# Ranking and attention of a graph network joined into one stage, with edge masks kept in DRAM

## The chip, the core and the metric
The kernel runs on one core of a Trainium2 chip. The metric is device time in microseconds from start to end of one execution: 4072.16 us before the change, the median of 3 runs (4068.31 to 4073.03).

## What is computed
A network of four layers over a graph of 3125 nodes (128 features) and 100000 edges, sorted by destination. Each layer's result is added to its input and normalised. The first layer is three hops of a normalised adjacency product, the second is the attention that the change is about, the third and fourth are a weighted and a typed neighbour sum. The second layer, cut from the reference:

```
h = (x @ W).reshape(N, H, C)                      # H = 4 heads, C = 32
ei = concat(edge_index, loops); row, col = ei     # row: the node, col: its neighbour
e = leaky_relu(h[row] . a_i + h[col] . a_j, 0.2)
mask = per head: the TOP_K = 8 largest e of each row (ties in order of the edges)
alpha = softmax of the kept e over each row
out = elu(segment_sum(alpha * h[col], row))
```

Within a row the own term is the same for all edges and the leaky ReLU is monotone, so the largest e are the neighbours with the largest score h[col] . a_j.

## The kernel before
Nodes are cut into 25 tiles of 128 (NP = 3200). Engines are given their work in stages: each `with g.phase()` is a block with semaphores of its own and ends in a barrier; GpSimd, which issues the indirect transfers (a gather or scatter of 128 rows by one instruction), also resets its queue between stages (L95 to L103).

**Counting edges** (`add_and_turn`, L405). `adj` is a 3200x3200 bf16 matrix of edge counts in SBUF. Edges come in 261 groups of 384. For each group DVE makes six one-hot instructions (`hot_key` L464, `hot_low` L466), PE multiplies them and adds the old counts (L515, L520), and ScalarE puts the sum into a window of 18 columns in each tile (L536). When the last group that touches tile column t has been put (`LAST_GROUP[t]`, one tile for every 10.7 groups), PE turns the blocks (t, i) and (i, t) in pieces of five (L486, L489), and ScalarE (L540) and DVE (L452, in `put_down`) write them back swapped. So `adj` ends up turned, and the column block t holds the unturned counts only until the swap. The kernel has another path for graphs that don't fit the windows (`in_windows`); it isn't taken here.

**Hops** (`propagate`, L811) use `adj` on PE. **Projection** (`project`, L948) writes, for each head, a table of 3200 rows of 33 numbers (32 features and the neighbour score) to DRAM, and the scores by head.

**Ranking** (`rank`, L1061). For each head DVE compares the broadcast scores with those of one tile of nodes at a time, in two halves of 13 and 12 tiles (L1154 to L1165); PE sums the comparisons to ranks (L1180); ScalarE turns them into codes, 16 x rank + 15 in 16 bits (L1193). GpSimd takes the diagonal of the code blocks (L1104), ScalarE sums it to each node's own rank (L1200, L1206), and GpSimd scatters the head's table to DRAM in the order of ranks, one indirect transfer for a tile (L1113). The first half's scatters run beside the second half's comparison. Codes of all four heads stay in SBUF.

**Attention** (`attend`, L1211) loops over tiles, with the four heads inside. PE turns a tile of `adj` back (L1259), DVE makes its mask, -min(count, 8) as a 16-bit pattern (L1315), and for each head ANDs it with the codes (L1319) and takes the eight largest (L1322): high bits are the rank, the low four give the number of parallel edges. GpSimd gathers eight ranked rows for each (L1274), and DVE and ScalarE compute the softmax, the weighted sum, ELU and the norm of the tile (`combine`, L1327). Search runs one tile ahead of combine. All engines' orders are written out in the code; each instruction waits on semaphore counts.

The lines that matter below: counting L464, L466, L452, L536; ranking L1104, L1113, L1154 to L1165; attention L1274, L1319, L1322.

## Time and profile before
| | us |
|---|---|
| median of 3 runs | 4072.16 |
| lowest, highest | 4068.31, 4073.03 |
| the profiled execution, its own time | 4076.23 |
| its span, first to last instruction | 4074.5 |
| granted TensorE clock, mean | 0.688 of full |

Busy over the span: PE 49%, DVE 60%, ScalarE 16%, GpSimd (POOL) 55%. The profile gives, for slices or stretches of the span, the busy time of each engine; for groups of instructions by line, their busy time, mean length and what ended the idle time ahead of them; and a timeline. Rows of the timeline begin with the start in us and the length in us; "idle before" stands in brackets with what released the engine. An engine's share of the whole span says little here, as stages have different limits: each is to be read by itself.

### The profile page before, as it was taken

The page shows a single profiled execution, that of the slowest core. Times are in us where ns is not written, and L with a number is a line of the kernel's source. Part 1 is how long each engine was busy: PE and PEld are TensorE (multiplying, and loading weights), DVE is VectorE, ACT ScalarE, POOL GpSimd, SP SyncE. Part 2 cuts the span into 40 slices and gives each one's busy share as a digit, 9 for nine tenths or more (in the row PEclk, how much of TensorE's full clock was granted, in tenths as well). Part 3 has the DMA queues.
Part 4 walks back from the last instruction along what each step waited for, and adds up shares of the span by engine and source line. Part 5 has one row for each costly group of instructions (what it writes and reads, how often), then busy time and mean ns, then how long its engine had stood idle before and what let it go on. Part 6 is the DMA issues. An engine that isn't in the chain of part 4 may idle for free. (4 is left out here: it accounts for less than half of the span.)

```text
span 4074.5 us, 50873 instructions
## 1 busy us (share of the span) xinstructions
PE 1999.8 (49%) x10800; PEld 1319.2 (32%) x10815; DVE 2429.3 (60%) x6949; ACT 632.7 (16%) x1447; POOL 2258.0 (55%) x2188
## 2 busy tenths in 40 slices
PE   3788799646610000000000199999744444444447
PEld 1344455412110000000000066666533333333336
DVE  7999543379967677767767487878432222222223
ACT  3455800001200010000001022222110000000001
POOL 2000000027667777777777277777447777777770
PEclk9999899889855555555555588998655555555558
DMA  0000000341101111111111122122111211111121
GB/s 13 1 2 2 16 0 16 40 49 26 32 11 15 15 15 15 15 15 16 15 15 15 41 53 53 53 53 53 36 49 52 53 52 53 52 53 52 53 52 39
DMA packets 130598, 128.53 MB, mean 32 GB/s; under 512 B 61868, under 2 KB 108336, under 8 KB 130416
## 3 DMA queue, kind: packets, MB, share of 16 engines
q0 software_dynamic: 67776, 95.16, 10.3%
q1 hardware_dynamic: 62260, 31.49, 3.9%
q8 instruction: 51, 0.84, 0.1%
q14 instruction: 127, 1.04, 0.1%
q10 hardware_dynamic: 384, 0.00, 0.0%
HBM read 116.56 MB, written 9.95 MB: 31 GB/s over the span
## 5 line engine op out<-in xcount | busy, mean ns | idle before, releaser
L1274 POOL DMA_INDIRECT rows<-ranked_rows,where x800 | 868.5, 1086 | 267.1 <-issue 243.5
L1413 POOL DMA_INDIRECT rows<-x,spot x783 | 740.4, 946 | 308.8 <-issue 171.0
L1456 PE MATMUL sums<-hot,rows 128*128 128x144 f32 x1566 | 465.1, 470 | 536.0 <-DMA rows<-x,spot 531.8
L1456 PEld LDWEIGHTS sums<-hot,rows 128*128 128x128 f32 x1566 | 381.3, 328 | 619.7 <-DVE hot L1429 334.0
L1259 PE MATMUL edges<-identb,adj 128*128 128x128 bf16 x625 | 83.5, 285 | 915.5 <-DVE mask L1315 880.4
L1546 POOL DMA_INDIRECT rows<-x,spot x435 | 417.6, 960 | 178.3 <-issue 128.9
L1438 DVE TENSOR_TENSOR by_type<-by_type,sums 128x144 f32 x261 | 79.5, 305 | 712.9 <-PE sums L1456 712.9
L987 POOL MEMSET a_diag<- 128x8 f32 x1 | 0.1, 104 | 713.4 <-POOLq L103 713.4
L1259 PEld LDWEIGHTS edges<-identb,adj 128*128 (+1 forms) x625 | 64.9, 106 | 934.4 <-issue 879.2
L1322 DVE MAX8 best<-key 128x8 uint32<-128x3200 uint16 x100 | 349.5, 3495 | 14.7 <-DVE key L1319 3.5
L866 PE MATMUL acc<-hop_parts,adj 128*128 128x384 bf16 x1875 | 312.0, 330 | 25.2 <-DVE hop_parts L709 25.2
L1591 DVE TENSOR_SCALAR hot_low<-keys_row,low,weight_part 128x128 bf16<-128x128 int16 x1044 | 276.2, 339 | 0.0
L464 DVE TENSOR_SCALAR hot_key<-keys_row,key 128x450 bf16<-128x450 int16 x783 | 261.8, 334 | 1.6 <-PEq L103 1.2
L1180 PE MATMUL rank<-below,ones 128*128 128x512 bf16 (+1 forms) x686 | 176.6, 374 | 133.9 <-DVE below L1165 113.9
L866 PEld LDWEIGHTS acc<-hop_parts,adj 128*128 x1875 | 185.1, 99 | 151.8 <-issue 33.0
L1664 PE MATMUL count<-hot_key,hot_low 128*128 128x450 bf16 x1044 | 222.2, 358 | 13.5 <-DVE hot_low L1591 11.8
L515 PE MATMUL count<-hot_key,hot_low 128*128 128x450 bf16 x783 | 192.8, 354 | 59.5 <-issue 33.1
L1429 DVE TENSOR_SCALAR hot<-keys_row,typed 128x144 f32<-128x144 int16 x783 | 180.1, 294 | 24.0 <-issue 18.0
L466 DVE TENSOR_SCALAR hot_low<-keys_row,low 128x128 bf16<-128x128 int16 x783 | 193.6, 247 | 0.1
L1403 ACT COPY spot<-source 128x3 uint32 x261 | 49.9, 194 | 899.9 <-PE sums L1456 899.9
L1319 DVE TENSOR_TENSOR key<-code,mask 128x3200 uint16<-128x3200 uint16 x100 | 182.6, 1826 | 3.4
L536 ACT CAST adj<-count 128x450 f32 x261 | 145.8, 559 | 170.5 <-PE count L520 168.5
(248 smaller groups left out, 3345.1 us busy)
## 6 DMA issues: line engine op xcount, KB each, us to landing
rows<-x,spot POOLq DMA_INDIRECT x1218, 2.5
rows<-ranked_rows,where POOLq DMA_INDIRECT x800, 2.4
score<-neighbour_scores SPq DMA_DIRECT2D x4, 832.0 KB, 5.3
rows<-x SPq DMA_DIRECT2D x10, 320.0 KB, 5.3
score<-neighbour_scores SPq DMA_DIRECT2D x4, 768.0 KB, 4.1
head_rows<-rows SPq DMA_DIRECT2D x4, 412.5 KB
rows<-head_rows SPq DMA_DIRECT2D x4, 412.5 KB, 4.7
x<-hop_parts SPq DMA_DIRECT2D x5, 320.0 KB, 2.6
```

The lines of the kernel that those rows point to most:

```text
L464: nc.vector.tensor_scalar(hot_key[:, b, c, :], g.keys_row[:, 0:KEYS], key[:, n, c:c + 1], None, ALU.is_equal)
L466: ins = nc.vector.tensor_scalar(hot_low[:, b, c, :], g.keys_row[:, 0:P], low[:, n, c:c + 1], None, ALU.is_equal)
L515: nc.tensor.matmul(count[b][:, 0:KEYS], hot_low[:, b, c, :], hot_key[:, b, c, :], start=(c == 0), stop=False)
L866: ins = nc.tensor.matmul(acc[b][:, :], adj[:, k, ds((i * UN + b) * P, P)], h[hop % 2][:, k, :], start=(k == 0), stop=(k == TILES - 1))
L1274: pool.indirect_dma_start(rows[:, b, j, :], None, att.ranked[h], bass.IndirectOffsetOnAxis(ap=where[:, b, j:j + 1], axis=0))\
L1319: step(nc.vector.tensor_tensor(key[:, :], code[:, h, :], mask[:, :].bitcast(U16), ALU.bitwise_and), norm.tick)
L1322: step(nc.vector.max(best[:, b, at], key[:, :]), norm.tick)
L1413: pool.indirect_dma_start(rows[:, b, c, :], None, x, bass.IndirectOffsetOnAxis(ap=spot[:, b, c:c + 1], axis=0))\
L1456: ins = nc.tensor.matmul(sums[b % UN][:, :], rows[:, b, c, :], hot[:, b % UN, c, :], start=(c == 0), stop=(c == CHUNKS - 1))
L1546: pool.indirect_dma_start(rows[:, j, c, :], None, x, bass.IndirectOffsetOnAxis(ap=spot[:, j, c:c + 1], axis=0))\
L1591: ins = nc.vector.tensor_scalar(hot_low[:, j % PLACES, c, part, :], g.keys_row[:, 0:P], cols["low"][:, ds(i * BATCH + j, 1), c], weight_pa ...
L1664: ins = nc.tensor.matmul(count[j % 2][:, :], hot_low[:, j % PLACES, c, part, :], hot_key[:, j % PLACES, c, :], start=(c == 0 and part == 0 ...
```

## The change
Masks are made while edges are counted. GpSimd computes the mask of the column block t from `adj` once its last group is put, ahead of the swap, into one of two buffers; SyncE stores it to a DRAM matrix `edge_masks` (3200x3200 int16) as runs of 128 columns. DVE waits for it before its first copy over tile t, and ScalarE before its last. `make_masks` does the same on the path that isn't taken. `rank` and `attend` become `rank_and_attend`, with the head outermost: DVE compares head h, searches its 25 tiles and then combines head h-1 in batches of five tiles; the mask of a tile is loaded by row from DRAM for each head (100 loads, a ring of six) and ANDed in place; GpSimd gathers head h's rows, takes head h+1's diagonals after tiles 17 and 21, and scatters head h+1's rows after head h's gathers. Normalisation is done in batches of five tiles after the last head. The loops are unrolled; `adj` is freed before the projection.

```diff
 def add_and_turn(g, adj, low, key, deg):      # GpSimd, after its two memsets
+            for t in range(TILES):
+                pool.wait_ge(put, LAST_GROUP[t] + 1)
+                if t >= 2:
+                    pool.wait_ge(mask_out[t % 2], t // 2 * 16)
+                pool.tensor_scalar(mask[:, t % 2, :, :], adj[:, :, t * P:(t + 1) * P], float(TOPK), -1.0,
+                                   ALU.min, ALU.mult).then_inc(masked, 1)
+
+        @block.sync
+        def _(sp):
+            for t in range(TILES):
+                sp.wait_ge(masked, t + 1)
+                sp.dma_start(g.masks[:, t * P:(t + 1) * P].rearrange("(k p) c -> p k c", p=P),
+                             mask[:, t % 2, :, :]).then_inc(mask_out[t % 2], 16)
+            for b in range(2):
+                sp.wait_ge(mask_out[b], (TILES - b + 1) // 2 * 16)
             def put_down(n):
                 for m, t, a, b in by_group.get(n, []):
+                    if a == 0:
+                        dve.wait_ge(masked, t + 1)
                     dve.wait_ge(turned, m + 1)
...
                 for m, t, a, e in by_group.get(n, []):
                     act.wait_ge(turned, m + 1)
+                    if e == t + 1:
+                        act.wait_ge(masked, t + 1)
                     nc.scalar.copy(adj[:, t, a * P:e * P], across[m % 2][:, 0:(e - a) * P]).then_inc(across_put, 1)
...
+def rank_and_attend(g, att, x1, x2):
...
+            for k in range(2):                              # GpSimd
+                diagonals(0, k)
+                scatter(0, k)
             for h in range(HEADS):
+                if h >= 1:
+                    for k in range(2):
+                        scatter(h, k)
+                pool.wait_ge(scattered, 16 * TILES * (h + 1))
+                for t in range(TILES):
+                    if h >= 2 and t % PIECE == 0:
+                        pool.wait_ge(used, (h - 2) * BATCHED + t // PIECE + 1)
+                    pool.wait_ge(found, h * TILES + t + 1)
+                    pool.sem_inc(pool_tick, 1)
+                    for k in range(TOPK):
+                        pool.indirect_dma_start(rows[:, h % 2, t, k, :], None, att.ranked[h],
+                                                bass.IndirectOffsetOnAxis(ap=where[:, h, t, k:k + 1], axis=0))\
+                            .then_inc(gathered[t // PIECE], 16)
+                    if h + 1 < HEADS and t in DIAGONAL_AFTER:
+                        diagonals(h + 1, DIAGONAL_AFTER.index(t))
...
+            def load_mask(h, t):                            # SyncE
+                n = h * TILES + t
+                if n >= RING:
+                    sp.wait_ge(found, n - RING + 1)
+                sp.dma_start(key[:, n % RING, :], g.masks[t * P:(t + 1) * P, :]).then_inc(mask_in[n % RING], 16)
...
+            def search(h, t):                               # DVE
...
+                row = key[:, n % RING, :].bitcast(U16)
+                nc.vector.tensor_tensor(row, code[:, h % 2, :], row, ALU.bitwise_and).then_inc(keyed, 1)
+                dve.wait_ge(keyed, n + 1)
+                step(nc.vector.max(best[:, h, t, :], row))
+                nc.vector.tensor_scalar(where[:, h, t, :], best[:, h, t, :], 4, None, ALU.arith_shift_right)\
+                    .then_inc(found, 1)
...
+            for h in range(HEADS):
+                compare(h)
+                for t in range(TILES):
+                    search(h, t)
+                if h >= 1:
+                    for q in range(BATCHED):
+                        combine(h - 1, q)
+            for q in range(BATCHED):
+                combine(HEADS - 1, q)
+                finish(q)
...
+            def take_ranks(h):                              # ScalarE
                 for k, (lo, hi) in enumerate(HALF):
                     act.wait_ge(summed, (2 * h + k + 1) * TILES)
...
                     ins.then_inc(coded, 1)
+                for k, (lo, hi) in enumerate(HALF):
                     for a, b in PIECES[k]:
...
```

`diagonals(h, k)` and `scatter(h, k)` hold the old code of GpSimd for one half, `combine` and `finish` the old `combine` for five tiles of one head and the rest of it.

## Rows read from the trace of the kernel before

**Rows 1.** The page: busy tenths of DVE and POOL in 40 slices of the span

```profile
DVE  7999543379967677767767487878432222222223
POOL 2000000027667777777777277777447777777770
```

**Rows 2.** Three stretches: length, busy PE, PEld, DVE, ACT, POOL; PEclk, DMA share, GB/s

```profile
60.00:410.00 350.00, 288.16 (x2098) 134.31 (x2098) 344.57 (x1626) 180.33 (x325) 0.16 (x2) 1.00 0.01 2
845.00:1112.00 267.00, 176.43 (x686) 53.74 (x700) 265.32 (x484) 41.23 (x208) 169.02 (x109) 0.95 0.13 32
1158.00:2270.00 1112.00, 73.35 (x550) 57.24 (x550) 789.02 (x904) 81.56 (x120) 867.74 (x800) 0.50 0.11 15
```

**Rows 3.** Groups of indirect transfers: gathers; scatters from 888 to 1112 us; a later stage's gathers

```profile
L1274 POOL DMA_INDIRECT rows<-ranked_rows,where x800 | 868.5, 1086 | 267.1 <-issue 243.5 <-DVE where L1323 23.5
...
L1113 POOL DMA_INDIRECT ranked_rows<-rows,own_rank x88 | 136.1, 1547 | 34.6 <-issue 24.7 <-ACT own_rank L1206 9.9
...
L1546 POOL DMA_INDIRECT rows<-x,spot x435 | 417.6, 960 | 178.3 <-issue 128.9 <-ACT spot L1509 49.4
```

**Rows 4.** Timeline: the last gather, and the first instruction of the next stage

```profile
2269.78 0.94 POOL L1274 DMA_INDIRECT rows<-ranked_rows,where  x1 [0.30 <-issue]
...
2285.36 2.73 DVE L1835 MEMSET weighted<- 128x3200 uint32 x1 [4.59 <-PEq L103]
```

**Rows 5.** Timeline of POOL in ranking: selects on blocks of 640

```profile
912.36 16.53 POOL L1104 TENSOR_SCALAR_AFFINE_SELECT diagonal<-code 128x640 int16<-128x640 int16 x1 [4.29 <-ACT code L1193]
930.56 0.75 POOL L1104 TENSOR_SCALAR_AFFINE_SELECT diagonal<-code 128x640 int16<-128x640 int16 x1 [1.67 <-ACT diagonal L1200]
```

**Rows 6.** Groups of POOL's elementwise instructions, shapes apart

```profile
L178 POOL MEMSET adj<- 128x20000 f32 x1 | 16.8, 16755 | 0.0
...
L1095 POOL TENSOR_SCALAR_AFFINE_SELECT later<-later 128x128 bf16<-128x128 bf16 x1 | 0.3, 292 | 0.1
```

**Rows 7.** Timeline of edge counting: a tile's last put, then its first copy down

```profile
206.90 0.54 ACT L536 CAST adj<-count 128x450 f32 x1 [0.61 <-PE count L520]
...
208.73 0.49 DVE L452 COPY adj<-down 128x640 bf16<-128x640 bf16 x1
```

**Rows 8.** DVE's comparison of 128 columns: beside that select's end, and as a group

```profile
928.13 0.84 DVE L1161 TENSOR_SCALAR below<-score,their_scores 128x128 bf16<-128x128 f32 x1
...
L1161 DVE TENSOR_SCALAR below<-score,their_scores 128x128 bf16<-128x128 f32 x8 | 2.8, 348 | 0.0
```

**Rows 9.** Groups of DVE's one-hot instructions in edge counting

```profile
L464 DVE TENSOR_SCALAR hot_key<-keys_row,key 128x450 bf16<-128x450 int16 x783 | 261.8, 334 | 1.6 <-PEq L103 1.2 <-PE count L520 0.2
...
L466 DVE TENSOR_SCALAR hot_low<-keys_row,low 128x128 bf16<-128x128 int16 x783 | 193.6, 247 | 0.1
```

**Rows 10.** End of edge counting; stores of head_rows, their issue, and stretches after it

```profile
422.23 0.18 DVE L475 COPY out_deg<-deg_ps 128x25 f32<-128x25 f32 x1 [1.95 <-PE deg_ps L500]
...
L979 SPq DMA_DIRECT2D head_rows<-rows x4: 366/5488/9010, 801.3 to 812.8; - x4
...
835.00:840.00 5.00, 0.00 (x0) 0.00 (x0) 0.00 (x0) 0.00 (x0) 0.00 (x0) 0.50 0.11 6
```

**Rows 11.** Timeline of ranking: first comparison, last half's first diagonal, last scatter, first gather

```profile
844.83 0.35 DVE L1154 SCALAR_TENSOR_TENSOR below<-score,their_scores,later 128x128 bf16<-128x128 f32 x1 [42.71 <-DMA score<-neighbour_scores]
...
1113.82 0.75 POOL L1104 TENSOR_SCALAR_AFFINE_SELECT diagonal<-code 128x640 int16<-128x640 int16 x1 [1.44 <-ACT code L1193]
...
1134.24 0.96 POOL L1113 DMA_INDIRECT ranked_rows<-rows,own_rank  x1 [0.30 <-issue]
...
1158.75 1.86 POOL L1274 DMA_INDIRECT rows<-ranked_rows,where  x1 [23.55 <-DVE where L1323]
```

**Rows 12.** Timeline of attention: one search, and the gather beside its AND

```profile
1169.57 1.83 DVE L1319 TENSOR_TENSOR key<-code,mask 128x3200 uint16<-128x3200 uint16 x1
1170.43 1.78 POOL L1274 DMA_INDIRECT rows<-ranked_rows,where  x1 [0.31 <-issue]
1171.54 3.50 DVE L1322 MAX8 best<-key 128x8 uint32<-128x3200 uint16 x1
```

More of the change, by code:

```diff
@@ L85, in __init__ @@
         self.wide = sb("wide", [1, 1], I32)
+        self.masks = nc.dram_tensor("edge_masks", [NP, NP], I16, kind="Internal").ap()
         self.tile_ends = sb("tile_ends", [1, 3, TILES // 3], I32)
@@ L435, in add_and_turn @@
             g.sem(ctx, n) for n in ("ones_made", "turned", "across_put", "down_put"))
+        mask = g.sbuf(ctx, "mask", [P, 2, TILES, P], I16)
+        masked = g.sem(ctx, "masked")
+        mask_out = [g.sem(ctx, "mask_out") for _ in range(2)]
         degrees, kept = g.sem(ctx, "degrees"), g.sem(ctx, "kept")
@@ L590, in _, with make_masks @@
             dve.wait_ge(by_dve, 1)
+def make_masks(g, adj):
+    nc = g.nc
+    with g.phase() as ctx:
+        mask = g.sbuf(ctx, "mask", [P, 2, NP], I16)
+        masked = g.sem(ctx, "masked")
+        mask_out = [g.sem(ctx, "mask_out") for _ in range(2)]
+        block = ctx.enter_context(nc.Block())
+        @block.vector
+        def _(dve):
+            for k in range(TILES):
+                if k >= 2:
+                    dve.wait_ge(mask_out[k % 2], k // 2 * 16)
+                nc.vector.tensor_scalar(mask[:, k % 2, :], adj[:, k, :], float(TOPK), -1.0, ALU.min, ALU.mult)\
+                    .then_inc(masked, 1)
+        @block.sync
+        def _(sp):
+            for k in range(TILES):
+                sp.wait_ge(masked, k + 1)
+                sp.dma_start(g.masks[k * P:(k + 1) * P, :], mask[:, k % 2, :]).then_inc(mask_out[k % 2], 16)
+            for b in range(2):
+                sp.wait_ge(mask_out[b], (TILES - b + 1) // 2 * 16)
 def turn(g, adj):
@@ L1116, in _, with diagonals @@
-            pool.wait_ge(scattered, 16 * TILES * HEADS)
+            def diagonals(h, k):
+                pool.wait_ge(coded, 2 * h + k + 1)
+                for a, b in PIECES[k]:
+                    if h + a >= 1:
+                        pool.wait_ge(added, h * TILES + a)
+                    pool.affine_select(
+                        out=diagonal[:, 0:b - a, :].bitcast(I16),
+                        in_=code[:, h % 2, a * P:b * P].rearrange("p (t c) -> p t c", c=P).bitcast(I16),
+                        compare_op=ALU.is_equal, fill=0.0, base=0, pattern=[[0, b - a], [-1, P]],
+                        channel_multiplier=1).then_inc(masked, 1)
@@ new lines, in scatter @@
+            def scatter(h, k):
+                pool.wait_ge(ranked, 2 * h + k + 1)
+                pool.wait_ge(rows_loaded[h % 2], 16 * (h // 2 + 1))
+                for t in range(*HALF[k]):
+                    pool.indirect_dma_start(att.ranked[h],
+                                            bass.IndirectOffsetOnAxis(ap=own_rank[:, t:t + 1], axis=0),
+                                            own_rows[:, h % 2, t, :], None).then_inc(scattered, 16)
+            for k in range(2):
+                diagonals(0, k)
+                scatter(0, k)
@@ L1188, in _ @@
             pieces = 0
-            for h in range(HEADS):
+            def take_ranks(h):
+                nonlocal pieces
                 for k, (lo, hi) in enumerate(HALF):
@@ new lines, in exponents @@
+            def exponents(h):
+                for q in range(BATCHED):
+                    act.wait_ge(e_ready, h * BATCHED + q + 1)
+                    nc.scalar.activation(ez[:, :], e[:, :], ACT.Exp).then_inc(ez_ready, 1)
+                    if h == HEADS - 1:
+                        act.wait_ge(neg_ready, q + 1)
+                        nc.scalar.activation(neg[:, :, :], neg[:, :, :], ACT.Exp).then_inc(elu_ready, 1)
+                        act.wait_ge(var_ready, q + 1)
+                        nc.scalar.activation(dev[:, :], mv[:, :, 1], ACT.Sqrt, bias=eps[:, :]).then_inc(dev_ready, 1)
@@ L1379, in gather_sum @@
+            act.wait_ge(vec, 1)
+            for h in range(HEADS):
+                take_ranks(h)
+                if h >= 1:
+                    exponents(h - 1)
+            exponents(HEADS - 1)
 def gather_sum(g, cols, x, acc):
```

300 lines of the change are left out of this document (118 added, 182 removed).

## The prediction
> **What bounds the kernel now.** I read the slices of the span first, then the busy time by stage, then single stretches in order of time. In the slices [rows 1] three stretches matter. From 60 to 410 us edges are counted: DVE is busy for 344.6 of 350 us and GpSimd for 0.16 [rows 2], so this stage is DVE's, with nothing to spare. From 845 to 1112 us nodes are ranked: DVE is busy for 265.3 of 267 us, the comparisons of four heads, 66.6 us each [rows 2]. From 1158 to 2270 us attention runs: GpSimd's 800 gathers go without a gap but the 0.3 us between two of them, while DVE is busy for 789 of 1112 us [rows 2, 3]. So attention is GpSimd's. Its last gather starts at 2269.8 and the next stage at 2285.4 [rows 4].
>
> **Part 1, the masks (inside the DVE-bound stage).** For each of 25 tiles GpSimd now reads 128x3200 counts and writes masks (a minimum and a product), and DVE may not copy the turned blocks over that tile before it is done. No such operation is in the trace. The nearest rows are GpSimd's select on int16: 0.75 us for 640 elements [rows 5] and 0.292 us for 128 [rows 6], so 0.9 ns an element, and 0.292 + 3072 x 0.9 = 3.1 us for 3200. A memset takes 0.84 ns an element [rows 6]; the low end is thus 3200 x 0.84 + 0.1 = 2.8 us. For the high end I allow twice the select's rate, 5.6 us. I take 3.2 us: it is one input and 16 bits, like the select.
> What of it lies beside other work? ACT puts the tile's last group at 206.90 + 0.54 = 207.4, and DVE's first copy over the tile starts at 208.7 [rows 7]: 1.3 us. If DVE ran on beside GpSimd, 3.2 - 1.3 + 0.2 (signals) = 2.1 us would be lost for each tile. But the two get in each other's way. A select of 640 elements, 0.75 us alone, lasted 16.5 us while DVE streamed comparisons, and the DVE instruction beside its end took 0.84 us, where the mean of that form is 0.35 [rows 5, 8]. DVE's instructions in the edge stage are of this kind: 450 elements in 334 ns against 128 in 247 [rows 9] is 0.27 ns an element, four times the pace of the search's maximum (3.50 us for 3200 [rows 12]), and one starts when the last ends. So either the mask waits until DVE stands still at its wait, or it starts and DVE stands still: both cost the whole 3.2 + 0.2 = 3.4 us. The Trainium skill, "SBUF — State Buffer", section "Who interferes with whom", says that a fast two-port DVE instruction and a GpSimd instruction exclude each other for a whole instruction; the row of 16.5 us agrees. "GPSIMD Engine Reference", section 3.1, in the same skill gives about 1.8 cycles at 1.2 GHz an element as the best rate of an ordinary loop; that would be 4.8 us a mask, and this term 115 us in place of 78.
> Steady part: 23 tiles x 3.4 = 78 us (bounds 48 by the 2.1 us, 133 by 5.6 + 0.2).
> The last two tiles fall in the tail. Their masks would be done near 414.3 and 417.7; the stage ended with 422.2 [rows 10] and now also waits for the last store. A store is 3200 runs of 256 bytes. The nearest are the four head_rows stores of 3200 runs of 132 bytes, which with a small one fill about 801 to 835 us [rows 10], so 7 to 8 us each: store 23 until 422, store 24 until 432. Taken: +10 us (bounds +4, and +22 if it goes by bytes, 14 us each). "DMA: Bandwidth & Descriptors", section Specifications, in the Trainium skill says that runs under 512 bytes do not reach line rate; that is the direction of the +22. For other tiles the store has a period of 17 us and two buffers, so it costs nothing; if it took over 34 us GpSimd would wait for it.
> Part 1: +88 us, from +52 to +155.
>
> **Part 2, one stage for ranking and attention (GpSimd's chain, head by head).** Now from the first comparison (844.8) to the next stage (2285.4): 1440.6 us [rows 4, 11]. After:
> - Comparison of head 0 and its code: 66.6 + 2.6 (844.83 + 4 x 66.6 = 1111.2, to the first diagonal of the last half at 1113.82) = 69 [rows 11].
> - Ranks of head 0. ScalarE's loop is split: it sums no diagonal before both halves are coded, so both halves' scatters come after the comparison. Two diagonals of 7 us, 25 scatters of 1.26 (0.96 + 0.30 [rows 11]), 5 searches beside them at 0.83, 2.6 landing: 53. First gather at 122 us; before, at 1158.75 - 844.83 = 314 [rows 11].
> - 800 gathers at 0.94 + 0.30 = 1.25: 1000.
> - The AND of the search holds the gather beside it: 1.78 instead of 0.94 [rows 12]. 90 left x 0.83 = 75, and 20 products in combining, 18: 93. Before: the mean of 1086 ns [rows 3] says 114.
> - 75 scatters of heads 1 to 3, now in line with the gathers: 75 x 1.26 = 95.
> - Six diagonals on GpSimd, with ScalarE's waits 5.3 each: 32. Three landings ahead of gathers: 9.
> - Three comparisons now run beside gathers. Beside them scatters took 1547 ns instead of 0.96 us [rows 3, 11], a period of 1.85 in place of 1.26: 66.6 us hold 36 of them, so 66.6 - 36 x 1.26 = 21 lost, x 3 = 64.
> - Tail: landing 2.4, combining five tiles 6, finishing them 8, a store 2, barrier 4.6: 23. Before, 2285.4 - 2269.8 - 0.9 = 14.6 [rows 4].
> Sum: 122 + 1000 + 93 + 95 + 32 + 9 + 64 + 23 = 1438, so -3 us. The three hidden comparisons (200 us) and the barrier between stages are paid back by scatters in line, contention and the later ranks. DVE is no bound: 66.6 + 25 x 5.7 (searches [rows 12]) + 5 x 7.5 (combining, estimated) = 247 us a head against 340 on GpSimd. DVE's mask instructions and PE's transposes leave this stage; gathers covered them: 0. The mask loads, 100 of 819 KB in rings of six, stand ahead of a search of 5.7 us each; broadcast score loads of this size landed in 5.3 us, so 0 unless gathers in flight throttle GpSimd.
> Bounds: -67 if gathers beside comparisons go as they do in the later stage with DVE at 85%, 960 ns [rows 3]; +40 if the 64 becomes 100 or a landing grows.
>
> **Sum.** +88 - 3 = +85. The profiled execution took 4076.2 us (span 4074.5), 4 above the median of the runs shown; 4072 + 85 = **4157 us**.
>
> **Rivals.**
> (a) **The overlap pays: faster.** DVE and GpSimd slip between each other's short instructions, as gathers do at 960 ns in the later stage [rows 3]. Then each mask costs 3.1 - 1.3 = 1.8 (41 us, +5 tail) and the comparisons hold nothing (-67): 4072 - 21 = 4051. It decides where a mask costs under 2.7 us. Against it: the 16.5 us [rows 5] and the scatters' mean [rows 3]. 0.12.
> (b) **DVE isn't held, only waits** at its own wait, part 2 as summed: +48 + 7 - 3 = +52, 4124. 0.15.
> (c) **The mask instruction is dearer**, over 4.2 us, priced at 5.6: +133 + 20 - 3 = +150, 4222. For it: the two-operation form has no row. 0.15. The 1.8 cycles of "GPSIMD Engine Reference" in the Trainium skill fall into this case, with 4072 + 115 + 10 - 3 = 4194. A worse one of the same place: with DVE held, PE would be busy 288 of 428 us, 67%. In ranking it was busy for 66% at a granted clock of 0.95 [rows 2], so I expect no fall; at half clock its 288 us would be 576, past 4257.
> (d) **The parts cancel, within 0.2%**: 0.03.
>
> **How the numbers follow.** The forecast has 0.55: port held, 3.2 us a mask, part 2 neutral. A difference under 0.2% (8 us) can't be told from none here. Faster 0.12 (a), same 0.03 (d), slower 0.85 (forecast, b, c). The range leaves out most of (a) and the worst of (c), together under 2 in 10: 4070 to 4240; the forecast's own is 4125 to 4195.
>
> **What the profile after would show.** Twenty-five GpSimd instructions in the edge stage of about 3.2 us each by their fitted end, or much longer spans when DVE streams; in each tile a hole in DVE, or one long DVE instruction, of 3 us; the stage longer by near 80 us and its end set by a store. The first gather about 122 us after the first comparison, both scatters of head 0 behind the comparison; gathers of some 1.5 us beside comparisons and 0.94 elsewhere; GpSimd without gaps to the end; ranking with attention within 30 us of 1440. It is wrong if DVE has no holes at the masks, if the masks take under 2 or over 6 us, or if gathers beside comparisons stay at 0.94 us.

## The result: slower, and by nearly three times the forecast

The changed kernel took 4308.6 us (median of four, 4305.6 to 4311.2), the kernel before 4072.6 (four, 4068.3 to 4083.4): ratio 1.058, interval 1.056 to 1.059, so +236 us. The direction was forecast; the size, 4157 us and at most 4240, was not.

The profiled execution has a span of 4304.3 us against 4074.5, +229.8. Three marks cut it. `scale` (ScalarE's first activation after the edge stage, L922, before L872) starts at 696.1 instead of 425.0: **+271.1**. From there to the first comparison it is 419.5 instead of 419.8: -0.3. From the first comparison to the stage behind attention it is 2518.4 - 1115.6 = 1402.8 instead of 1440.6 [rows 4, 11]: **-37.8**. The rest: -3.2. So the loss is all in the masks, and the joined stage gained.

The groups of the edge stage after (engine, line, names and shapes, count | busy us, mean ns | idle before). They answer to [rows 9]:

```profile
L486 DVE TENSOR_SCALAR hot_key<-keys_row,key 128x450 bf16<-128x450 int16 x783 | 401.0, 512 | 9.4 <-PE count L542 6.8 <-PEq L105 1.2
L488 DVE TENSOR_SCALAR hot_low<-keys_row,low 128x128 bf16<-128x128 int16 x783 | 298.8, 382 | 0.0
L453 POOL TENSOR_SCALAR mask<-adj 128x3200 int16<-128x3200 bf16 x25 | 276.4, 11055 | 349.6 <-ACT adj L558 349.5
```

The mask instruction takes 11.06 us, 3.46 ns an element, where 3.2 us was taken and 5.6 was the high end. The two one-hot groups are busy for 244 us longer than in [rows 9], though their work is the same. One tile on the timeline, first GpSimd (start, us, engine, line), then VectorE:

```profile
284.24 11.30 POOL L453 TENSOR_SCALAR mask<-adj 128x3200 int16<-128x3200 bf16 x1 [12.59 <-ACT adj L558]
```

```profile
284.35 0.32 DVE L486 TENSOR_SCALAR hot_key<-keys_row,key 128x450 bf16<-128x450 int16 x1
284.60 10.99 DVE L488 TENSOR_SCALAR hot_low<-keys_row,low 128x128 bf16<-128x128 int16 x1
295.58 0.49 DVE L474 COPY adj<-down 128x640 bf16<-128x640 bf16 x1
```

GpSimd starts at 284.24, and the one-hot of 128 elements that VectorE issues next, 0.24 us otherwise, ends when GpSimd does. The copy over the tile, which waits for the mask by semaphore, finds it done. That is the hole the prediction described (one long instruction), at 11 us instead of 3.2. The last one-hot starts at 661.8 instead of 409.0: 252.8 us, or 23 x 10.99. The tail behind it grows from 16.0 to 34.3 us:

```profile
664.51 22.04 POOL L453 TENSOR_SCALAR mask<-adj 128x3200 int16<-128x3200 bf16 x2 [14.14 <-ACT adj L558]
...
675.52 11.42 SPq L460 DMA_DIRECT2D edge_masks<-mask  x2
675.52 0.89 DVE L474 COPY adj<-down 128x640 bf16<-128x640 bf16 x2 [13.26 <-POOL mask L453]
```

Two masks in a row (22.04), their stores issued at 675.5 and about 11 us later, landing 5.2 us each. 252.8 + 18.3 = 271.1: the whole.

PE's clock fell in this stage. The windows (length, busy PE, PEld, DVE, ACT, POOL with counts, PEclk, DMA share, GB/s) of the edge stage, of the lead-in of the joined stage, of its gathers, and of one comparison beside gathers:

```profile
60.00:660.00 600.00, 336.19 (x2047) 147.62 (x2047) 590.65 (x1616) 181.11 (x323) 254.58 (x25) 0.80 0.16 32
1115.00:1237.00 122.00, 44.46 (x175) 13.37 (x175) 118.03 (x150) 11.58 (x59) 36.48 (x31) 0.75 0.46 143
1237.00:2496.00 1259.00, 135.84 (x525) 40.69 (x525) 834.11 (x1041) 55.07 (x213) 967.16 (x893) 0.57 0.27 72
1320.00:1387.00 67.00, 46.08 (x175) 13.75 (x175) 64.32 (x121) 3.32 (x7) 56.64 (x35) 0.92 0.17 41
```

A granted clock of 0.80 means the lower level for part of the time (1.00 before [rows 2]); PE was busy 336 of 600 us. It cost little: VectorE's waits for PE's counts grew from 0.2 us [rows 9] to 6.8, so at most some 7 of the 252.8 us can be the clock's; whether they are was not tried. In the joined stage, the gathers, scatters and diagonals in that 1259 us:

```profile
L1209 POOL DMA_INDIRECT rows<-ranked_rows,where x800 | 859.0, 1074 | 251.5 <-issue 242.3 <-DMA ranked_rows<-own_rows,own_rank 6.0 <-DVE where L1304 3.1
L1191 POOL DMA_INDIRECT ranked_rows<-own_rows,own_rank x75 | 96.3, 1284 | 22.9 <-issue 22.9
L1181 POOL TENSOR_SCALAR_AFFINE_SELECT diagonal<-code 128x640 int16<-128x640 int16 x12 | 9.9, 822 | 10.1 <-ACT diagonal L1405 10.0
L1181 POOL TENSOR_SCALAR_AFFINE_SELECT diagonal<-code 128x384 int16<-128x384 int16 x3 | 1.6, 520 | 5.0 <-ACT diagonal L1405 5.0
L1181 POOL TENSOR_SCALAR_AFFINE_SELECT diagonal<-code 128x256 int16<-128x256 int16 x3 | 1.2, 406 | 5.0 <-ACT diagonal L1405 5.0
```

The first gather starts at 1237.5, 121.9 us after the first comparison (forecast 122). Beside the first of the three comparisons (65.0 us, from 1319.4) 32 gathers start and take 1.70 us each (forecast: 36 of some 1.5 in 66.6). From the last gather (2495.9) to the next stage are 22.5 us (23). What came out smaller is the search's hold on gathers:

```profile
1403.23 0.94 POOL L1209 DMA_INDIRECT rows<-ranked_rows,where  x1 [0.30 <-issue]
1404.48 1.43 POOL L1209 DMA_INDIRECT rows<-ranked_rows,where  x1 [0.30 <-issue]
```

```profile
1403.26 1.83 DVE L1301 TENSOR_TENSOR key<-code,key 128x3200 uint16<-128x3200 uint16 x1
1405.12 3.50 DVE L1303 MAX8 best<-key 128x8 uint32<-128x3200 uint16 x1
```

The AND of 1.83 us starts with a gather and holds only the next one, 1.43 instead of 0.94; the forecast had +0.84 each time [rows 12]. In the trace 81 of the 100 ANDs start within 0.03 us after a gather, and each of these adds about 0.5 us to the next. A search then takes 5.47 us, just four gathers with one of them held (3 x 0.94 + 1.43 + 4 x 0.30), so the two loops stay in step. By terms: gathers with all their idle time 859.0 + 251.5 = 1110.5 (forecast 1000 + 93 + 64 + 9 = 1166), scatters 96.3 + 22.9 = 119.2 (95), diagonals 32.8 (32).

### The profile page after: what moved, and what is told of

It is laid out like the page before. It is cut to its first block and busy times, and to the rows that moved or that the text cites. A ratio compares the mean times of both kernels' runs of the same rounds, so it can differ in the third digit from the quotient of the medians.

```text
span 4304.3 us, 47404 instructions
## 1 busy us (share of the span) xinstructions
PE 1972.3 (46%) x10189; PEld 1268.9 (29%) x10190; DVE 2569.7 (60%) x6759; ACT 572.3 (13%) x1362; POOL 2487.2 (58%) x2213
## 5 line engine op out<-in xcount | busy, mean ns | idle before, releaser
L1209 POOL DMA_INDIRECT rows<-ranked_rows,where x800 | 859.0, 1074 | 251.5 <-issue 242.3
L453 POOL TENSOR_SCALAR mask<-adj 128x3200 int16<-128x3200 bf16 x25 | 276.4, 11055 | 349.6 <-ACT adj L558 349.5
L486 DVE TENSOR_SCALAR hot_key<-keys_row,key 128x450 bf16<-128x450 int16 x783 | 401.0, 512 | 9.4 <-PE count L542 6.8
L1303 DVE MAX8 best<-key 128x8 uint32<-128x3200 uint16 x100 | 349.5, 3495 | 3.5
L537 PE MATMUL count<-hot_key,hot_low 128*128 128x450 bf16 x783 | 228.8, 407 | 261.2 <-DVE hot_low L488 238.3
L488 DVE TENSOR_SCALAR hot_low<-keys_row,low 128x128 bf16<-128x128 int16 x783 | 298.8, 382 | 0.0
L1382 PEld LDWEIGHTS rank<-below,ones 128*128 128x128 bf16 x700 | 54.1, 100 | 819.6 <-issue 629.9
L1717 PE MATMUL count<-hot_key,hot_low 128*128 128x450 bf16 x1044 | 221.8, 358 | 14.3 <-DVE hot_low L1644 11.9
L1301 DVE TENSOR_TENSOR key<-code,key 128x3200 uint16<-128x3200 uint16 x100 | 183.2, 1832 | 10.1 <-ACT code L1397 10.1
```

Source lines behind the costliest of these rows:

```text
L453: pool.tensor_scalar(mask[:, t % 2, :, :], adj[:, :, t * P:(t + 1) * P], float(TOPK), -1.0, ALU.min, ALU.mult).then_inc(masked, 1)
L486: nc.vector.tensor_scalar(hot_key[:, b, c, :], g.keys_row[:, 0:KEYS], key[:, n, c:c + 1], None, ALU.is_equal)
L488: ins = nc.vector.tensor_scalar(hot_low[:, b, c, :], g.keys_row[:, 0:P], low[:, n, c:c + 1], None, ALU.is_equal)
L537: nc.tensor.matmul(count[b][:, 0:KEYS], hot_low[:, b, c, :], hot_key[:, b, c, :], start=(c == 0), stop=False)
L1209: pool.indirect_dma_start(rows[:, h % 2, t, k, :], None, att.ranked[h], bass.IndirectOffsetOnAxis(ap=where[:, h, t, k:k + 1], axis=0))\
L1303: step(nc.vector.max(best[:, h, t, :], row))
```

## The experiments

The kernel before is timed anew beside each group; times compare with that one. `scale` is the start of the activation that follows the edge stage (before 425.0, after 696.1), "one-hot" the start of the last one-hot (409.0, 661.8).

| run | us | before beside it | ratio, interval | scale | one-hot |
|---|---|---|---|---|---|
| bench | 4299.4 | 4081.1 | one run, no interval | | |
| no_wait | 4311.2 | 4081.1 | one run, no interval | 698.5 | 665.4 |
| dve_mask | 4099.1 | 4081.1 | 1.0039 (1.0025 to 1.0053) | 480.0 | 458.2 |
| dve_mask_early | 4079.7 | 4081.1 | 0.9986 (0.9976 to 0.9995) | 479.3 | 458.8 |
| masks_alone | 4350.6 | 4086.6 | one run, no interval | 695.5 | 660.4 |
| pool_copy | 4326.7 | 4086.6 | 1.0587 (1.0569 to 1.0604) | 484.3 | 466.9 |
| pool_five | 4333.5 | 4086.6 | one run, no interval | 717.0 | 680.5 |
| act_mask_early | 4079.3 | 4086.6 | 0.9981 (0.9972 to 0.9990) | 484.1 | 457.9 |
| act_mask_now | 4060.6 | 4079.8 | 0.9954 (0.9940 to 0.9967) | 469.1 | 444.9 |
| act_mask_spread | 4049.0 | 4079.8 | 0.9924 (0.9911 to 0.9938) | 462.1 | 438.8 |
| hold_bench | 4248.3 | 4079.8 | one run, no interval | | |
| hold_length | 4218.7 | 4082.3 | one run, no interval | | |
| pool_five_spread | 4125.8 | 4082.3 | 1.0106 (1.0090 to 1.0123) | 537.5 | 503.0 |

### bench: is 11 us the instruction's own?

A phase ahead of the stages of before, every GpSimd instruction alone (three of the twelve forms; `TOPK` is 8):

```
+step(pool.tensor_scalar(out_i[:, :].rearrange("p (t c) -> p t c", c=P), wide[:, :, 0:P], float(TOPK), -1.0, ALU.min, ALU.mult))
+step(pool.tensor_scalar(out_i[:, :], flat[:, :], float(TOPK), None, ALU.min))
+step(pool.tensor_copy(out_i[:, :], flat[:, :]))
...
```

> The kernel before, with a phase ahead of its stages in which GpSimd alone runs single instructions of 3200 elements, each twice, with VectorE idle, and then VectorE the mask instruction. Question: is the 11.06 us of the mask instruction (3.46 ns an element) the instruction's own rate, or was it slowed by VectorE and the transfers beside it? Own-rate theory: the same form takes 10.8 to 11.2 us here too, and 640 elements 2.2 us. Contention theory: it takes 2.9 to 5.6 us here (0.9 ns an element by the select, 1.75 at the bound). Which part of the form is dear: if it is the second operation, minimum alone takes half (5.5 us); if it is the conversion to int16, bf16 to bf16 falls and the plain copy to int16 stays dear; if it is the strided read, the contiguous one falls. VectorE's own: 0.9 us contiguous or strided (0.25 ns an element as its 80-element one-hots).

```profile
L186 POOL TENSOR_SCALAR out_i<-wide_in 128x3200 int16<-128x3200 bf16 x2 | 22.0, 11003 | 49.5 <-DVE flat_f L166 49.4
...
L193 POOL TENSOR_SCALAR out_f<-flat_f 128x3200 f32<-128x3200 f32 x2 | 22.0, 10980 | 0.2
L188 POOL TENSOR_SCALAR out_i<-flat_in 128x3200 int16<-128x3200 bf16 x2 | 22.0, 10980 | 0.2
...
L190 POOL TENSOR_SCALAR out_i<-flat_in 128x3200 int16<-128x3200 bf16 x2 | 16.6, 8299 | 0.2
...
L197 POOL TENSOR_SCALAR_AFFINE_SELECT out_i<-out_i 128x3200 int16<-128x3200 int16 x2 | 5.7, 2852 | 0.2
L195 POOL CAST out_i<-flat_in 128x3200 int16<-128x3200 bf16 x2 | 5.7, 2850 | 0.1
...
L189 POOL TENSOR_SCALAR out_i<-flat_in 128x640 int16<-128x640 bf16 x2 | 4.7, 2344 | 0.2
```

Own rate: 11.0 us with VectorE idle. Strides, int16 and f32 change nothing. One operation takes 8.3 us (bf16 and f32 alike) and the second 2.7 more, so the half that was guessed for a single one is wrong. The select that the prediction leaned on takes 2.85 us for 3200 elements, just as its 0.9 ns foretold, but it belongs to the class of the copy (2.85) and the memset (2.76 for 3200); arithmetic is another class. VectorE makes the same mask in 1.82 us read by strides and 0.99 us contiguous.

### no_wait: a hold, or a wait?

```
-pool.tensor_scalar(mask[:, t % 2, :, :], adj[:, :, t * P:(t + 1) * P], float(TOPK), -1.0,
+pool.tensor_scalar(mask[:, t % 2, :, :], blank[:, :, :], float(TOPK), -1.0,
...
-                    if a == 0:
-                        dve.wait_ge(masked, t + 1)
...
-                    if e == t + 1:
-                        act.wait_ge(masked, t + 1)
```

> After, with GpSimd's mask instruction reading a tile of its own that holds 1.0, so that VectorE and ScalarE no longer wait for it; the masks are then -1 throughout, and the kernel leaves out the reading of the edge counts, so the ranking and the attention work on wrong neighbours in the same time. Hold theory (the instruction holds VectorE's one-hot instructions, whatever it reads): the edge stage stays about 250 us (220 to 271) longer than before, scale still starts near 690 us, the one-hot instruction under each mask instruction still takes about 11 us, total 4285 to 4310. Wait theory (the loss is VectorE's and ScalarE's wait for the mask): the stage falls back to within 30 us of before (425 to 455), total 4040 to 4070.

```profile
286.41 10.97 DVE L490 TENSOR_SCALAR hot_low<-keys_row,low 128x128 bf16<-128x128 int16 x1
```

Neither VectorE nor ScalarE waits for this mask or shares a tile with it (SyncE alone does, to store it); a one-hot still lasts about 11 us in each tile, 10.97 here, and `scale` starts at 698.5. The hold stands, rival (b) falls for this instruction.

### dve_mask and dve_mask_early: the same masks from VectorE

```
+                    if a == 0:
+                        dve.wait_ge(put, LAST_GROUP[t] + 1)
...
+                        nc.vector.tensor_scalar(mask[:, t % 2, :, :], adj[:, :, t * P:(t + 1) * P], float(TOPK),
+                                                -1.0, ALU.min, ALU.mult).then_inc(masked, 1)
```

> After, with the mask instruction on VectorE (at the first transpose-back of each tile) and none on GpSimd. If the GpSimd instruction is the whole loss, one VectorE instruction of 0.9 to 3.4 us per tile replaces 11.06: 25 of them add 20 to 85 us to the edge stage, whose VectorE was the busiest engine, scale starts at 445 to 510 instead of 696, and the total is 4055 to 4125; best value 4065 (25 x 0.9 plus the tail of two stores of 5 us and the -38 of the joined stage). Rival: the stores to DRAM and the order of the tiles cost part of the 271 us on their own; then the stage stays above 550 and the total above 4160.

The edge stage costs +55 instead of +271. The last one-hot is 49.2 us later than before, of which the 23 masks ahead of it are 41.9 (1.82 us each), and the tail grows by 5.8. So moving this one instruction off GpSimd takes away 216 of the 271 us. The total is +18 against before, inside the range given, but the best value was 4065, or -7; it priced the strided form at the 0.9 us of the contiguous one. +55 - 38 = +17 agrees.

The second adds, for head 0, the first half's codes and diagonal sums ahead of the wait for the second half:

```
+                    if h == 0:
+                        take_codes(h, k, lo, hi)
```

> The same, with ScalarE's old order for head 0: the first half's codes and diagonal sums before it waits for the second half's, so that the first half's scatters run beside the second half's comparison. Expected against the run before it: 20 to 28 us less (first gather 94 to 100 us after the first comparison instead of 122), all of it in the lead-in of the joined stage; total near 4040. Rival: the scatters held by VectorE's comparison stretch, or the comparison by the scatters, so that under 8 us is gained.

It gained 19.4 us, just under the 20 to 28 expected; the total of 4040 failed with the 4065 that it was built on. The first gather starts 993.9 - 898.3 = 95.6 us after the first comparison. So the order that the change gave up is worth half of what the joined stage gained.

### masks_alone: do the two parts add?

Before, with the edge stage of after, its masks stored and not read.

> Before, with the edge stage of after (masks made by GpSimd and stored), and ranking and attention as they were before, which do not read the masks. If the two parts of the change are independent: the edge stage grows by 271 us and nothing else moves, total 4072 + 271 + about 0 = 4335 to 4350, so that the joined stage alone is worth -35 to -41. Rival: part of the -38 comes from elsewhere (the clock, the place of the transfers), and then the total differs from 4344 by more than 10.

+264 against its own before, `scale` at 695.5, and 1430.6 us from the first comparison to the last gather where before had 1425.0. The rival's sign, a total over 10 us from 4344, did not come (4350.6), though the expected +271 was missed by 7. The parts are independent to some 7 us, as far as one run can tell.

### pool_copy: the forecast's own price

```
-                pool.tensor_scalar(mask[:, t % 2, :, :], adj[:, :, t * P:(t + 1) * P], float(TOPK), -1.0,
-                                   ALU.min, ALU.mult).then_inc(masked, 1)
+                pool.tensor_copy(mask[:, t % 2, :, :], adj[:, :, t * P:(t + 1) * P]).then_inc(masked, 1)
```

> After, with GpSimd's mask instruction replaced by a plain copy to int16, 2.85 us in the bench against 11.0 (the masks are then +count instead of -count: the minimum and the sign are left out, so the search picks wrong keys in the same time). This is the prediction's own sum at about its own price. Theory (VectorE is held for the whole instruction, and nothing else of the masks costs): hold 3.0 to 3.1 us a tile x 23 = 70 plus 10 for the last two stores: scale starts near 505 (495 to 515), total 4108 to 4128. Rival (the loss is not proportional to the instruction, for example a fixed cost per tile of the waits or the stores): scale above 540, total above 4150. Other rival (a copy does not hold VectorE as the arithmetic does): scale below 460, total below 4075.

```profile
L453 POOL CAST mask<-adj 128x3200 int16<-128x3200 bf16 x25 | 73.4, 2940 | 341.1 <-ACT adj L557 341.1
```

The edge stage answers: 2.94 us an instruction, last one-hot 57.9 us later than before, 2.5 a tile, tail +1.4, `scale` +59. That is the forecast's mechanism near the forecast's price, and it costs 59 where the prediction's sum said 88 and this run's own guess 70 to 90. The total does not answer. With +count as mask the AND keeps the low four bits alone, so the search finds rank 0 every time and all gathers read the same row. A gather lands after 35.3 us in the median instead of 2.4 (the last numbers of the view of a tile are us from issue to landing, min, median, max):

```profile
DMA to landing us min/median/max: 3.5/35.3/90.2
```

My claim that the work would take the same time was wrong for everything behind the search. That the repeated row is the reason is likely, but was not tried.

### pool_five: shorter instructions

```
-                pool.tensor_scalar(mask[:, t % 2, :, :], adj[:, :, t * P:(t + 1) * P], float(TOPK), -1.0,
-                                   ALU.min, ALU.mult).then_inc(masked, 1)
+                for a in range(0, TILES, 5):
+                    pool.tensor_scalar(mask[:, t % 2, a:a + 5, :], adj[:, a:a + 5, t * P:(t + 1) * P], float(TOPK),
+                                       -1.0, ALU.min, ALU.mult).then_inc(masked, 1)
```

> After, with the mask instruction cut into five of 640 elements (2.34 us each in the bench), VectorE and ScalarE waiting for all five. If VectorE gets the port for one pair or more of one-hots between two GpSimd instructions, it recovers up to 5 x 0.6 us a tile: scale near 640 to 680, total 4255 to 4295. If it is held through all five as through one, the stage grows with the sum 5 x 2.34 = 11.7 against 11.06 us: scale at 700 to 715, total 4312 to 4325.

```profile
292.13 12.26 POOL L454 TENSOR_SCALAR mask<-adj 128x640 int16<-128x640 bf16 x5 [12.09 <-ACT adj L559]
```

```profile
292.38 0.73 DVE L489 TENSOR_SCALAR hot_low<-keys_row,low 128x128 bf16<-128x128 int16 x1
293.03 0.33 DVE L487 TENSOR_SCALAR hot_key<-keys_row,key 128x450 bf16<-128x450 int16 x1
...
304.43 0.49 DVE L475 COPY adj<-down 128x640 bf16<-128x640 bf16 x1 [10.90 <-POOL mask L454]
```

`scale` at 717.0 and the total lie just past the second guess (700 to 715, 4312 to 4325), but the reason is another. VectorE runs on at its own pace beside the first piece, reaches its wait for all five, and stands there for 10.90 us. Its longest one-hot is 0.83 us. So the loss of 11 us can come in two ways in the same place, and the short instruction does not hold like the long one.

### hold_bench and hold_length: who is held, and how long

> The kernel before with a phase ahead of its stages in which VectorE runs eight kinds of instruction four times each, first with GpSimd idle, then beside one GpSimd arithmetic instruction of 11 us on tiles of its own. Question: which of VectorE's instructions are held? Hold theory: the 16-bit ones from and to SBUF (one-hot, AND, copy) stand until the GpSimd instruction ends, so one of the four lasts about 11 us; the f32 one-source comparison and the f32 copy from PSUM, the reduction and the eight largest go on at their own pace. Rival: everything on VectorE stands (the engine as a whole), so all eight kinds show one instruction of about 11 us. Other rival: nothing stands unless both touch the same tile; then no instruction is lengthened by over 1 us.

Eight forms, each four times alone and four times beside an instruction of 11 us on other tiles (min/median/max ns):

```profile
L166 DVE TENSOR_SCALAR hot_out<-a x8: 576/577/11261, 12.4 to 27.7; 128x1600 bf16<-128x1600 int16 x8
```

```profile
L169 DVE TENSOR_SCALAR o<-a x8: 1026/1027/11682, 74.3 to 92.8; 128x1664 f32<-128x1664 f32 x8
```

```profile
L171 DVE TENSOR_REDUCE o<-a x8: 1886/1886/1887, 113.8 to 127.6; 128x1 f32<-128x1664 f32 x8
```

```profile
L173 DVE COPY o<-ps x8: 691/691/692, 162.1 to 167.6; 128x512 f32<-128x512 f32 x8
```

One instruction of about 11 us appears for the 16-bit one-hot, the 16-bit AND (12.1) and copy (11.6), and also for the f32 comparison (11.7) and the f32 sum of two (11.3), so I was wrong to leave f32 out. The reduction, the eight largest (3495 to 3496 ns in all eight) and the copy from PSUM go on.

> The kernel before with a phase ahead of its stages in which VectorE runs 50 one-hots of 450 elements back to back (12.5 us when alone), beside nothing; beside GpSimd's arithmetic instruction cut as 1 x 3200, 2 x 1600, 3 x 1024, 5 x 640 and 12 x 256 elements; and beside the plain copy cut as 1 x 3200, 3 x 1024 and 5 x 640. Question: does the hold last as long as the GpSimd instruction at every length, or does it need a long one? If it goes with the instruction: longest one-hot 11.0, 5.5, 3.6, 2.3 and 1.0 us, and 2.9, 0.95 and 0.6 beside the copies. If it belongs to the long instruction alone: 11.0 for the first, and from some size on under 0.9 us, with the sum of all 50 near 13 us.

50 one-hots of 450 elements, beside arithmetic of 1 x 3200, 2 x 1600, 3 x 1024 and 5 x 640, and beside one copy of 3200 and three of 1024:

```profile
L172 DVE TENSOR_SCALAR hot_out<-a x50: 258/265/11082, 15.8 to 35.8; 128x450 bf16<-128x450 int16 x50
```

```profile
L173 DVE TENSOR_SCALAR hot_out<-a x50: 259/271/5651, 36.4 to 56.3; 128x450 bf16<-128x450 int16 x50
```

```profile
L174 DVE TENSOR_SCALAR hot_out<-a x50: 262/265/1109, 57.0 to 67.0; 128x450 bf16<-128x450 int16 x50
```

```profile
L175 DVE TENSOR_SCALAR hot_out<-a x50: 266/271/791, 75.9 to 85.6; 128x450 bf16<-128x450 int16 x50
```

```profile
L177 DVE TENSOR_SCALAR hot_out<-a x50: 265/268/2923, 112.1 to 123.9; 128x450 bf16<-128x450 int16 x50
```

```profile
L178 DVE TENSOR_SCALAR hot_out<-a x50: 264/265/1111, 125.0 to 136.7; 128x450 bf16<-128x450 int16 x50
```

Longest one-hot: 11.08, 5.65, then 1.11 and 0.79 us. At 3200 and 1600 elements the hold is the whole instruction. At 1024 and 640 it is as long as beside a copy of that size (1.11 and 0.79, the second from the case of five copies of 640), not as the arithmetic. Both guesses hold in part, and the step lies between 1024 and 1600 elements.

But these two cases show one piece each, for GpSimd was held in turn. On the timeline, VectorE's 50 one-hots and the first piece of 640:

```profile
75.89 9.95 DVE L175 TENSOR_SCALAR hot_out<-a 128x450 bf16<-128x450 int16 x50 [8.60 <-POOL mine_out L203]
```

```profile
75.94 10.46 POOL L162 TENSOR_SCALAR mine_out<-mine 128x640 int16<-128x640 bf16 x1
```

The piece ends only when VectorE's stream has ended; the other four then run alone and take 2.34 us each. At 1024 it is the same: 11.10 us for the first piece, 3.62 for the other two. At 256 elements both get on: 1.24 us a piece beside the stream, 1.06 alone, and no one-hot over 0.47. What happens inside GpSimd was not tried.

### pool_five_spread: the masks on GpSimd with the waits taken apart

```
+            pieces.append((min(LAST_GROUP[t] + 2 + 2 * q, GROUPS - 1), t, a, b))
...
+                    dve.wait_ge(masked, chunk_of[t, a] + 1)
...
+                    act.wait_ge(masked, chunk_of[e - 1, t // PIECE_BLOCKS * PIECE_BLOCKS] + 1)
```

> The mask in five instructions of 640 elements on GpSimd (2.36 us each), but VectorE and ScalarE wait for each piece alone, the turns and copies of a tile start two groups of edges after its last and follow in every second group, and ScalarE's old order for head 0 is back. In the run with five pieces and one wait for all of them, VectorE's longest one-hot was 0.83 us and its loss stood as a wait of 10.9 us in each tile. Theory (a short GpSimd instruction does not hold VectorE; the whole-instruction hold belongs to the long one): GpSimd's 11.8 us fit beside the tile's 15.2 us, VectorE's one-hots stay at 0.33 and 0.25 us, scale starts at 435 to 465, total 4020 to 4060. Rival (VectorE went unheld there only because it stood at its wait, and is held by any GpSimd piece as soon as both run): one-hots of about 2.3 us appear, 5 a tile, scale starts at 640 to 720, total 4240 to 4320.

```profile
L456 POOL TENSOR_SCALAR mask<-adj 128x640 int16<-128x640 bf16 x125 | 301.7, 2414 | 166.2 <-ACT adj L561 147.7 <-DMA edge_masks<-mask 10.5
L489 DVE TENSOR_SCALAR hot_key<-keys_row,key 128x450 bf16<-128x450 int16 x783 | 296.1, 378 | 7.2 <-PE count L545 5.8 <-PEq L105 1.3
L491 DVE TENSOR_SCALAR hot_low<-keys_row,low 128x128 bf16<-128x128 int16 x783 | 293.8, 375 | 0.0
```

Between the two, and outside both ranges: `scale` at 537.5, 159 us better than after and 112 worse than before. The one-hots are 134 us longer than in [rows 9], 1.08 us for each of the 125 pieces, and none is over 0.83. A piece holds VectorE for under half of its 2.4 us, at its start and at its end, as in this one:

```profile
226.12 2.60 POOL L456 TENSOR_SCALAR mask<-adj 128x640 int16<-128x640 bf16 x1 [6.71 <-ACT adj L561]
```

```profile
226.38 0.70 DVE L491 TENSOR_SCALAR hot_low<-keys_row,low 128x128 bf16<-128x128 int16 x1
...
228.07 0.70 DVE L491 TENSOR_SCALAR hot_low<-keys_row,low 128x128 bf16<-128x128 int16 x1
```

The one-hots between these two take their usual 0.33 and 0.24 us. So even in short pieces the masks on GpSimd are not free here.

### act_mask_early, act_mask_now, act_mask_spread: ScalarE makes the masks

```
+                for t, a in chunks_by_group.get(n, []):
+                    act.wait_ge(put, LAST_GROUP[t] + 1)
...
+                    nc.scalar.activation(mask[:, t % 2, a:a + PIECE_BLOCKS, :],
+                                         adj[:, a:a + PIECE_BLOCKS, t * P:(t + 1) * P], ACT.Copy,
+                                         scale=-1.0).then_inc(masked, 1)
```

> The kernel of the run before this group with VectorE's mask instruction moved to ScalarE, in five activations of 640 elements per tile (scale -1; the minimum with 25 is left out, which changes nothing for counts up to 25), one in each of the five groups of edges after the tile's last, and ScalarE's old order for head 0. ScalarE was idle for 203 us of the edge stage, and an activation of 640 elements takes 0.69 us: 125 of them are 86 us in that idle time. Theory (VectorE is the bound of the edge stage and ScalarE holds nothing of it): the stage grows by 5 to 20 us over before instead of 54, scale starts at 430 to 445, total 4030 to 4050 against 4080 with VectorE making the masks. Rival: in the five groups after a tile ScalarE has 0.56 + 0.69 + 0.69 us of work a group against a period of 1.4, so the put of the counts comes late and PE waits for it; then up to 0.5 x 5 x 25 = 60 us, and the total is 4080 again.

(The constant of the minimum is 8, not 25. A count of 9 to 16 fits the four low bits of a code too.) `scale` at 484.1, no better than VectorE's own 480, and the total as the rival had it, 4079.3: VectorE's copy over the tile stood 27.5 us waiting for masks, and its one-hots 18.0 for PE's counts. Next, each activation one group earlier:

```
-    chunks = [(min(LAST_GROUP[t] + 1 + a // PIECE_BLOCKS, GROUPS - 1), t, a)
+    chunks = [(min(LAST_GROUP[t] + a // PIECE_BLOCKS, GROUPS - 1), t, a)
```

> The kernel with the masks on ScalarE, its five activations of a tile each one group of edges earlier: the first right behind the put that completes the tile. In the run before, scale started at 484 instead of 430 to 445; VectorE's copy over the tile stood waiting for the mask for 27.5 us in 22 waits, and for PE's counts 18.0 us. Theory (VectorE stands in order behind a copy whose mask comes just too late): both waits go, scale starts at 435 to 465, total 20 to 45 us below before. Rival (ScalarE has more work in the five groups than a group lasts, so the counts come late whatever the order): scale stays at 475 to 490, total within 10 us of the run before it.

`scale` is at 469.1, 15 us earlier and between the two guesses; the total is 19 us below its own before, where the run above had -7. The wait for masks is gone (0.2 us left), but PE's counts still came late: 22.0 us. Each guess had a part. Last, the pieces of a tile in every second group:

```
-            pieces.append((min(LAST_GROUP[t] + 1 + q, GROUPS - 1), t, a, b))
+            pieces.append((min(LAST_GROUP[t] + 1 + 2 * q, GROUPS - 1), t, a, b))
...
+    chunks = [(min(LAST_GROUP[t] + 2 * (a // PIECE_BLOCKS), GROUPS - 1), t, a)
```

> The same with activations, turns and copies of a tile spread over ten groups of edges instead of five (one piece in every second group), so that ScalarE has 0.56 + 0.74 + 0.69 us in one group and 0.56 in the next. If ScalarE's crowding is what is left: scale starts another 10 to 25 us earlier than in the run above it (at 430 to 445), though the last tile's pieces come at the end anyway. If nothing is crowded any more: the same time within 5 us.

```profile
L485 DVE TENSOR_SCALAR hot_key<-keys_row,key 128x450 bf16<-128x450 int16 x783 | 260.7, 333 | 6.4 <-PE count L541 4.1 <-PEq L105 1.3 <-ACT mask L563 0.2
...
L487 DVE TENSOR_SCALAR hot_low<-keys_row,low 128x128 bf16<-128x128 int16 x783 | 192.5, 246 | 0.0
...
L563 ACT ACTIVATE mask<-adj 128x640 int16<-128x640 bf16 x125 | 91.3, 737 | 0.8
...
L473 DVE COPY adj<-down 128x640 bf16<-128x640 bf16 x50 | 24.4, 489 | 34.1 <-PE down L510 33.8
```

`scale` is at 462.1, 7 us earlier where 10 to 25 were expected. VectorE's wait for counts is 4.1 us, and its one-hots are as long as in [rows 9]. This version is faster than both kernels: by 0.76% (interval 0.62 to 0.89) than before, by about 6% than after. What is left of the +37 us is VectorE waiting in order for turned blocks (33.8 us in this view, 7.3 in before's) and the tail.

## Why the prediction missed

- **Price of the mask instruction: the failed step.** "I take 3.2 us: it is one input and 16 bits, like the select." It measured 11.06, and 11.0 alone; the select itself takes 2.85 for that size. Even the high end, 5.6 us, was only half of it. With 11.06 in its own formula the prediction's steady part is 23 x 11.26 = 259 us, where 252.8 was measured. With the measured tail and joined stage that makes 4072 + 259 + 18 - 38 = 4311 in all; with its own +10 and -3 it would be 4338.
- **"Both cost the whole"**: right for this instruction. VectorE was held for the whole of it, with and without a wait (no_wait). It is a property of long instructions: 1600 elements held whole, 1024 did not (hold_length), and with shorter pieces the wait takes its place (pool_five). The Trainium skill, "SBUF — State Buffer", section "Who interferes with whom", has the shared ports locked for the whole instruction. The holds of 11.08 and 5.65 us agree; those of 1.11 us at 1024 elements and 0.79 at 640, beside GpSimd instructions that lasted 11.10 and 10.46, do not. Its statement there that reductions never contend agrees with 1886 ns in all eight.
- The prediction's evidence for the hold was a select of 640 elements that lasted 16.5 us beside VectorE's stream. In the edge stage no mask waited so: the 25 took 10.98 to 11.30 us, and it was VectorE that stood. The first piece of 640 in hold_length, 10.46 us, is like that select. So the evidence was of the other kind; the prediction allowed for both and priced them alike, and did not say which it would be.
- **Rival (c)** named the right place and the wrong size. The Trainium skill's 1.8 cycles at 1.2 GHz ("GPSIMD Engine Reference", section 3.1), an estimate of 4.8 us for a mask, were nearer than the select and still less than half of 11.06.
- **At about the forecast's own price** the masks cost 59 us, not 88 (pool_copy): 2.5 a tile instead of 3.4, and the stores' tail 1.4 instead of 10; a store lands in 5.2 us, not 7 to 8. That second error went the other way.
- **"I expect no fall"** of the clock was wrong (0.80 instead of 1.00) and of little account, 7 us at most. The "past 4257" at half clock does not follow from its terms: 576 us in place of 428 adds 148 to 4157, which is 4305. That this is near the measured time is chance, for the clock's part was 7 us at most and the rest was the mask's price.
- **Part 2** came out at -38 instead of -3. Lead-in 121.9 (122), diagonals 32.8 (32), landings 9.1 (9) and end 22.5 (23) were as forecast. The mis-sized term is the 93 us for search and combining on gathers: it measured 55. In all, gathers are 104 us longer than at 0.944 us each, 49 of it beside comparisons, 46 beside ANDs and 9 in the rest; an AND adds 0.5 us, not 0.84. The three comparisons cost 71 instead of 64: those 49 on gathers and 22 on scatters, which are most of the 24 by which the scatters were dearer. This is read from the trace; no run isolated the AND.

## What to carry to other kernels

Price an instruction on GpSimd by its class, not by its size and type: copies and selects at 0.9 ns an element say nothing of arithmetic at 2.6 and 3.4. Work placed on an idle engine is free only if it takes neither the port nor the place in order of the busy one; here VectorE, the bound, would itself have made the mask in 1.8 us rather than stand 11. Where the helper engine has slack in the mean, look at when its results are due and where its work bunches: starting ScalarE's same 125 activations one group earlier was worth 15 us of the edge stage, and spreading them, with the turns and copies, over twice as many groups 7 more.

## What the hardware showed that was not expected

GpSimd's arithmetic with a constant costs 2.6 ns an element for one operation and 3.4 for two, for the types and strides tried here. The hold on VectorE changes its nature with the size of the GpSimd instruction: 5.65 us at 1600 elements, 1.11 at 1024. An f32 comparison of one source is held just as a 16-bit one; a reduction, the eight largest and a copy from PSUM are not. And the conflict has a second side: beside one-hots back to back, a GpSimd instruction of 640 or 1024 elements lengthens one of them (to 0.79 and 1.11 us) and then does not end before the stream does: 10.46 us instead of 2.34, and 11.10 instead of 3.62. In the edge stage, where VectorE's stream mixes one-hots of 450 and 128 elements with copies, pieces of 640 took 2.41 us on average. What made the difference was not tried.
